# Loads and row splits moved to other places in a fused two-layer decoder kernel

### Which function is being tuned?

```python
# layer 0, per batch
x1 = norm(x + x @ (W * blockmask).T + b)       # "linear"; mask by 32x32 blocks
x2 = norm(x1 + attention(x1, ctx, ctx))        # 32 heads of 32, 8 key groups
rows = norm(x2 + slot_ffn(x2))                 # tables: aux_keys, aux_values, Wu1, Wq ...
# self attention over the 16-batch axis, grouped heads, then a projection
x4 = norm(rows + proj(attn(rows @ Wqkv.T)))
# layer 1, per batch
y = norm(x4 + attention(x4, ctx, ctx))
out = norm(y + experts(y, A_w, B_w, Wq_w, keys))  # 64 experts of rank 8, top 16
```

### What does the change do?

- At the start, the rows of batch 1 are loaded and split beside those of batch 0 (into `tT_hi`, `tT_lo`), and the first 16 of the 24 products of batch 1's first half are issued right behind batch 0's products. The tables go out on ScalarE's queue, two after each weight chunk; the update weights stay on the sync queue. Batch 0's keys are scaled, split and stored before its queries, and its first half of keys and values is loaded before the queries are stored.
- The identity is loaded once and kept for all three stages.
- The experts' weights get the buffers in which the self-attention stage kept its rows (`both`), and are loaded by the sync queue in six transfers at the end of that stage, after the last product with the rows and ahead of the last stores of `x4`.
- At the start of layer 1 the keys wait for batch 0's rows to land, only half of the keys and values go ahead of the queries, and TensorE no longer waits for the small loads before the first turn.

```diff
+        ident = io["ident_sb"]
-            a_hi, a_lo = sb("a_hi", [P, KT, BN], F32R), sb("a_lo", [P, KT, BN], F32R)
+            a_hi, a_lo = (x[:, 0:KT * BN].rearrange("p (k n) -> p k n", k=KT) for x in io["both"])
...
-            def load_tables():
+            def load_update():
                 sp.wait_ge(chunk_done, 2 * KT)
+                sp.wait_ge(split_x, 2)
...
-                for dst, src in tables:
-                    sp.dma_start(dst, src).then_inc(ld_tables, 16)
...
-                if first and on(3):
-                    if on(2):
+                if first and on(3) and t != -2:
+                    if t == -3:
+                        sp.dma_start(oT[:], io["xT"][1]).then_inc(ld_xt, 16)
+                    else:
                         sp.wait_ge(xt_free, w.next(xt_free))
                     sp.dma_start(xt[:], io["xT"][t + 3]).then_inc(ld_xt, 16)
+                if first and t == -1:
+                    sp.wait_ge(c_stored, w.next(c_stored, 64))
+                    load_keys(0, 0)
+                    load_values(0, 0)
                 if not first and t == -1:
-                    for h in range(2):
-                        load_keys(0, h)
-                    for h in range(2):
-                        load_values(0, h)
+                    sp.wait_ge(ld_x, 16)
+                    load_keys(0, 0)
+                    load_values(0, 0)
...
                 if first and t == -2:
-                    load_tables()
+                    load_update()
+                    store_keys(w, 0)
...
                     load_queries(t + 1, 0)
+                    if t == -1:
+                        load_keys(0, 1)
+                    if first and t == -1:
+                        load_queries(0, 1)
+                        load_values(0, 1)
...
                         first_linear(w)
+                        pe.wait_ge(split_x, w.next(split_x))
+                        pe.wait_ge(lin_read, 1)
+                        products(spare[0:S, :], (tT_hi, tT_lo), (w0_hi, w0_lo), slice(0, 512), KT, 0, HEADSTART)
...
-                if not first and t == -2:
-                    pe.wait_ge(small_in, 16 * len(small))
...
-                    if not first and (t, n) in ((1, 19), (2, 3)):
-                        pe.wait_ge((ld_a, ld_b)[t - 1], 16 * 8)
+                    if not first and (t, n) == (1, 19):
+                        pe.wait_ge(io["experts_in"], 16 * 6)
...
                     nc.scalar.copy(w0_hi[:, k, :], stage[(KT + k) % NST]).then_inc(chunk_hi, 1)
+                    for dst, src in tables[2 * k:2 * k + 2]:
+                        act.dma_start(dst, src).then_inc(ld_tables, 16)
...
-                    if not first and t in (0, 1) and n % 3 == 0 and n < 24:
-                        load_expert(t, n // 3)
...
+                    if first and (t, n) == (-2, 26):
+                        low_keys(w)
...
+            sp.wait_ge(expert_stored, 32 * 8)
+            sp.wait_ge(feat_ok, feat_count(GROUPS - 1, UNITS - 1, 1))
+            for chunks in (slice(0, 4), slice(4, 7), slice(7, 8)):
+                for dst, src in zip(io["both"], (io["expert_hi"], io["expert_lo"])):
+                    sp.dma_start(dst[:, D * chunks.start:D * chunks.stop].bitcast(F32),
+                                 src[:, chunks, :].rearrange("p m n -> p (m n)")).then_inc(io["experts_in"], 16)
             store_rows(1)
-            sp.wait_ge(expert_stored, 32 * 8)
```

More of the change, by code:

```diff
@@ L89, in token_stage @@
         spare = ctx.enter_context(nc.psum_tensor(f"L{layer}_spare", [P, 512], F32))
-        ident = sb("ident", [P, P])
+        ident = io["ident_sb"]
         nmask = sb("nmask", [P, T])
@@ L165, in token_stage @@
             res_ok, rscore_ok, top_ok, z_hi_ok, z_lo_ok = (s("res_ok"), s("rscore_ok"), s("top_ok"), s("z_hi_ok"), s("z_lo_ok"))
-            a_hi, a_lo = sb("a_hi", [P, KT, BN], F32R), sb("a_lo", [P, KT, BN], F32R)
+            a_hi, a_lo = (x[:, 0:KT * BN].rearrange("p (k n) -> p k n", k=KT) for x in io["both"])
             r_both = sb("r_both", [P, KT, 2, NE], F32R)
             scT, fold = sb("scT", [P, S]), sb("fold", [P, NE])
-            b_hi, b_lo = sb("b_hi", [P, 4, D], F32R), sb("b_lo", [P, 4, D], F32R)
+            b_hi, b_lo = (x[:, KT * BN:].rearrange("p (k n) -> p k n", k=4) for x in io["both"])
             sc = sb("sc", [P, NE])
@@ L183, in token_stage @@
             chunk_done, chunk_masked, chunk_hi = s("chunk_done"), s("chunk_masked"), s("chunk_hi")
-            ld_blocks, sums_ok, ld_tables, ld_bias, ld_u, u_split = (
-                s(n) for n in ("ld_blocks", "sums", "ld_tables", "ld_bias", "ld_u", "u_split"))
+            sums_ok, ld_tables, ld_bias, ld_u, u_split = (
+                s(n) for n in ("sums", "ld_tables", "ld_bias", "ld_u", "u_split"))
             rk_ok, rkT_ok, values_ok, u_val_ok, rr_ok = s("rk"), s("rkT"), s("values"), s("u_val"), s("rr")
@@ L198, in token_stage @@
             chunk_in = [s(f"chunk_in{i}") for i in range(NST)]
-            small = [(ident[:], io["ident"]), (nmask[0:S, :], io["mask"])]
+            small = [(blocks[:], io["blocks"]), (ident[:], io["ident"]), (nmask[0:S, :], io["mask"])]
             tables = [(wrT[:], io["wrT"]), (keysT[:], io["keysT"]), (wr[:], io["wr"]),
@@ L204, in token_stage @@
         else:
-            r_ok, r_hi_ok, ld_a, ld_b = s("r"), s("r_hi"), s("ld_a"), s("ld_b")
+            r_ok, r_hi_ok = s("r"), s("r_hi")
             rq, rkeysT = sb("rq", [16, D]), sb("rkeysT", [16, NE])
-            small = [(ident[:], io["ident"]), (rq[:], io["rq"]), (rkeysT[:], io["rkeysT"]), (nmask[0:S, :], io["mask"])]
+            small = [(rq[:], io["rq"]), (rkeysT[:], io["rkeysT"]), (nmask[0:S, :], io["mask"])]
         def live(t):
@@ L274, in load_queries, with store_keys @@
                                      qs[nb, part, h].rearrange("(r d) x -> d r x", r=NR)).then_inc(ld_kq[h], 16)
+            def store_keys(w, nb):
+                sp.wait_ge(c_lo_ok, w.next(c_lo_ok))
+                for part, src in ((0, c_hi), (1, c_lo)):
+                    for h in range(2):
+                        sp.dma_start(ks[nb, part, h], src[:, h, :].bitcast(F32)).then_inc(c_stored, 16)
             def load_weights():
@@ L312, in body @@
                         sp.wait_ge(k_free[1], w.next(k_free[1]))
-                    if first or t:
+                    if t:
                         load_keys(t, 1)
-                    load_queries(t, 1)
+                    if not first or t:
+                        load_queries(t, 1)
                 if on(1):
@@ L319, in body @@
                     store_queries(w, t + 1, 1)
[L320 to L324, removed]
+                if first and on(1) and t >= 0:
+                    store_keys(w, t + 1)
                 if first and on(2):
@@ L345, in body @@
                 if on(1):
-                    if first:
+                    if first and t >= 0:
                         sp.wait_ge(c_stored, w.next(c_stored, 64))
@@ L349, in body @@
                         sp.wait_ge(k_free[0], w.next(k_free[0]))
-                    if first or t >= 0:
+                    if t >= 0:
                         load_keys(t + 1, 0)
@@ L366, in body @@
                         sp.wait_ge(v_free[0], w.next(v_free[0]))
-                    if first or t >= 0:
+                    if t >= 0:
                         load_values(t + 1, 0)
+                    elif not first:
+                        load_values(0, 1)
             turns(sp, body)
@@ L435, in body @@
                     residual(w, 0)
-                if first and on(3):
+                if first and on(3) and t != -2:
                     pool.wait_ge(x_hi_ok, w.next(x_hi_ok))
+                    if on(2):
+                        pool.wait_ge(x_ok, t + 3)
                     p.tensor_tensor(x_lo[:], xt[:], x_hi[:].bitcast(F32), ALU.subtract).then_inc(split_x, 1)
                     pool.drain().then_inc(xt_free, 1)
+                    if t == -3:
+                        pool.wait_ge(x_hi_ok, w.next(x_hi_ok))
+                        p.tensor_tensor(tT_lo[:], oT[:], tT_hi[:].bitcast(F32), ALU.subtract).then_inc(split_x, 1)
             for one in stale:
@@ L545, in block_sums @@
             def block_sums():
-                pe.wait_ge(ld_blocks, 16)
+                pe.wait_ge(small_in, 16 * len(small))
                 pe.wait_ge(chunk_done, KT)
                 pe.matmul(turned[:, 0, 0:KT * 32], blocks[:], brow[:], start=True, stop=True).then_inc(sums_ok, 1)
-                pe.wait_ge(small_in, 16 * len(small))
             def slot_tables(n):
@@ L581, in router_keys @@
                 mm.then_inc(r_ok, 1)
+            HEADSTART = 16
             def linear(t, w, n, on):
@@ L587, in linear @@
                     pe.wait_ge(lin_read, w.next(lin_read))
+                left = (tT_hi, tT_lo) if t == -1 else (x_hi, x_lo)
                 if t == -2:
@@ L596, in linear @@
                         pe.wait_ge(ra_ok, t - 1)
```

(52 more changed lines are left out.)

### Where does the old version spend its time?

How to read it: one execution, slowest core, us unless ns; L and a number is a source line. 1 busy time by engine, 2 the same in 40 slices (tenths; PEclk the granted TensorE clock), 3 DMA queues, 4 the chain that set the end, 5 groups by cost and what they waited for, 6 DMA issues and landing times. The chain is left out here.

```text
span 3286.3 us, 67042 instructions
## 1 busy us (share of the span) xinstructions
PE 3090.8 (94%) x25912; PEld 2573.5 (78%) x25912; DVE 1837.1 (56%) x4632; ACT 1342.1 (41%) x3692; POOL 872.4 (27%) x751
## 2 busy tenths in 40 slices
PE   4999999996899999999999999999999689999997
PEld 3888888874688888888878888888887578888886
DVE  6788888886434433443253333333243468888885
ACT  2777777774211111111111111111111477777784
POOL 2222222212323332343235332443233001111110
PEclk8999999997799999999999999999999799999999
DMA  8777777762123212231144111221121775555551
GB/s 267 180 182 199 191 183 189 175 165 81 64 68 88 84 39 65 84 91 52 52 161 148 52 58 61 81 78 52 58 65 59 203 196 151 150 149 149 149 144 46
DMA packets 228350, 386.87 MB, mean 118 GB/s; under 512 B 56145, under 2 KB 177585, under 8 KB 228034
## 3 DMA queue, kind: packets, MB, share of 16 engines
q1 hardware_dynamic: 224978, 373.59, 41.2%
q10 hardware_dynamic: 3056, 8.99, 0.9%
HBM read 291.59 MB, written 90.91 MB: 116 GB/s over the span
## 5 line engine op out<-in xcount | busy, mean ns | idle before, releaser
L751 ACT ACTIVATE L_probs<-L_masked,L_least 112x375 f32<-112x375 f32 x1024 | 627.0, 614 | 114.6 <-DVE L_least L887 108.7
L887 DVE CUSTOM_DVE_ANT_0 L_masked<-L_scores,L_nmask 112x375 f32<-112x375 f32 x1024 | 551.5, 544 | 162.4 <-PE L_scores L482 126.3
L1449 PE MATMUL sa_banks<-sa_x_hi,sa_w_hi 128*128 128x480 f32 (+2 forms) x1536 | 559.2, 364 | 2.0 <-DVE sa_x_lo L1710 2.0
L487 PEld LDWEIGHTS L_turned<-L_ident,L_probs 112*125 112x125 f32 x3072 | 457.4, 190 | 124.0 <-issue 42.3
L1449 PE MATMUL sa_banks<-sa_x_hi,sa_w_lo 128*128 128x480 f32 (+2 forms) x1536 | 549.7, 358 | 0.0
L487 PE MATMUL L_turned<-L_ident,L_probs 112*125 112x112 f32 x3072 | 528.5, 281 | 22.1 <-DVE L_probsT L881 17.7
L1449 PE MATMUL sa_banks<-sa_x_lo,sa_w_hi 128*128 128x480 f32 (+2 forms) x1536 | 549.2, 358 | 0.0
L482 PE MATMUL L_scores<-L_krep,L_qrep 128*112 128x376 f32 x1024 | 418.9, 410 | 10.9 <-DMA L_qrep<-query_parts 9.0
L746 ACT COPY L_probsT<-L_turned 125x336 f32<-125x336 f32 x768 | 336.3, 438 | 166.3 <-PE L_turned L487 161.3
L1751 DVE TENSOR_TENSOR sa_acc<-sa_acc,sa_banks 128x512 f32<-128x512 f32 x224 | 154.1, 688 | 416.8 <-PE sa_banks L1508 416.8
L1508 PE MATMUL sa_banks<-sa_p_hi,sa_o_hi 128*128 128x512 f32 x896 | 365.4, 408 | 0.0
(11 more groups left out here) (293 smaller groups left out, 5085.0 us busy)
## 6 DMA issues: line engine op xcount, KB each, us to landing
L_qrep<-query_parts SPq DMA_DIRECT2D x256, 224.0 KB, 6.2
sa_raw<-in_wqkvU_dram SPq DMA_DIRECT2D x96, 512.0 KB, 3.5
L_krep<-ctx_parts SPq DMA_DIRECT2D x256, 188.0 KB, 4.3
sa_raw<-in_wprojU_dram SPq DMA_DIRECT2D x64, 512.0 KB, 3.5
query_parts<-L_qT_hi SPq DMA_DIRECT2D x64, 224.0 KB, 9.0
query_parts<-L_qT_lo SPq DMA_DIRECT2D x64, 224.0 KB, 10.0
L_xcur<-x SPq DMA_DIRECT2D x32, 448.0 KB, 4.7
L_val<-in_ctx_dram SPq DMA_DIRECT2D x64, 187.5 KB
```

The costliest lines, as they stand in the source:

```text
L487: mm = pe.transpose(turned[0:TC, m % 2, S * j:S * j + S], probs[0:S, m % 4, TC * j:TC * j + TC], ident[0:S, 0:S])
L751: nc.scalar.activation(probs[0:S, e % 4, :], masked[0:S, e % 4, :], ACT.Exp, bias=least[0:S, e:e + 1], scale=-1.0, accum_out=rsum[0:S, e:e ...
L887: v.tensor_tensor_reduce(out=masked[0:S, n % 4, :], in0=scores[0:S, (NH * t + n) % 3, 0:T], in1=nmask[0:S, :], scale=1.0, scalar=HUGE, op0 ...
L1449: mm = pe.matmul(feat[u % 2][i][:, 0:t.stop - t.start], a[:, u % 2, k, :], b[:, k, t], start=(n == 0), stop=(n == 3 * KT - 1))
```

### What were the times without the change?

| | |
|---|---|
| median of 3 runs | 3288.41 us (3285.53 to 3290.49) |
| profiled execution | 3288.13 us |
| span in the trace | 3286.3 us |
| mean granted TensorE clock | 0.971 of full speed |
| TensorE matmul busy | 3090.8 us, 94% |
| VectorE busy | 1837.1 us, 56% |
| ScalarE busy | 1342.1 us, 41% |
| GpSimd busy | 872.4 us, 27% |

### Did it help?

The kernel now needs 1.0% less time.

| | before | changed |
|---|---|---|
| median | 3289.36 us (3285.53 to 3290.49, 4 runs) | 3256.26 us (3252.67 to 3261.61, 4 runs) |
| ratio | | 0.990, 95% interval 0.9884 to 0.9916 |
| profiled execution | 3288.13 us | 3261.61 us |

The change makes the kernel 33 us faster by the medians; 3265 us with a range of 3254 to 3278 was forecast. The two profiled executions stand 26.5 us apart.

A forecast was written before the change was run, and what follows sets the result against it. The prediction took TensorE to bound the kernel nearly everywhere except the start and the seam into layer 1. It summed 3288 us less 7 at the start less 16 at the seam to 3265 us, range 3254 to 3278.

The forecast's parts named there:

- 7 us at the start: Start of the kernel: early products and sooner queries, less costs, sum to 6 to 8 us saved, likeliest 7.
- 16 us at the seam into layer 1: Seam into layer 1: sooner first turn, shorter queries' wait and moved experts together save about 16 us.
- take 5 to 6 us off the way to batch 1's norm: Start: 16 products issued early fill TensorE's first gap of 6.46 us and save some 5 to 6 us.
- let the queries land sooner too: Start: with tables out of their way and keys loaded before, queries nearly land sooner as needed; no separate size.
- set 2 us against this: Start: costs of about 1 us for rows ahead of the block mask and 1 us for keys' low part on VectorE.
- about 1 us was forecast for the extra rows: Start: rows loaded ahead of the block mask cost about 1 us.
- 1 to 3 were forecast: Seam: first turn waits for the rows of x4 alone, not the mask's landing, an estimated 1 to 3 us sooner.
- 3 to 4 forecast: Seam: queries' wait of 6.2 us shrinks by 3 or 4, as half the keys and values no longer go first.
- 10 to 13 us forecast for the experts: Seam, layer 1: moving the experts' 16 pieces to a stretch with idle DMA engines gives 10 to 13 us back.
- the one wait of 8.8 us: TensorE's wait during the experts' 16 pieces, taken to be keys and queries queued behind the experts.
- The rival on the slow side: Weight chunks starve at the start, late experts' transfers hold back x4's last stores: some 3298 us; slower by over 0.2%: 0.03.

### Why the forecast held, and what it was wrong about

The forecast was 3288 us less 7 us at the start less 16 us at the seam into layer 1; the kernel lost 33 us. Side and range held, with the time near the low end, and one term of the measured sum was not in it at all.

**The main cause.** Two parts make nearly all of the gain: added alone to the kernel before, they give 3262.45 us against 3291.94, 29.5 of the 33 us. One is a wait of GpSimd for VectorE (16.0 us when added alone). The other is loading the experts' weights in the stage before (some 13 us more). What the rest of the change adds is not clear of noise.

**The missing term: a wait that speeds up the engine waited for.** The diff lets GpSimd's subtraction of the low part of the next rows start only when VectorE has normed the batch ahead (`pool.wait_ge(x_ok, t + 3)`). I read the diff for loads and products and passed over this line as mere ordering. Put alone into the kernel before, it takes the time from 3290.73 to 3274.74 us; taken out of the changed kernel, it costs 13.3 us. The rows that show it were in the trace of before: the norm took 2.68 us a time, of the same shape as the other norm in the batch, which took 0.81 us, and in its timeline it began within 0.01 us of GpSimd's 2.12 us subtraction and ended 0.55 us behind it. With the wait it takes 0.81 us, GpSimd's operation is no slower (2.12 and 2.11 us), and the period of a batch falls by 0.80 us, over nearly all of 16 batches. VectorE is busy 56% of the span before, but in layer 0 it is at 8 tenths; of the 1.9 us that each norm lost, 0.8 us reached the period.

The Trainium skill, page "SBUF — State Buffer", section "Who interferes with whom", says that GpSimd's only SBUF ports are VectorE's second pair, that `tensor_scalar` can run in a mode that takes both pairs, and that whoever issues first holds the shared pair for the whole instruction while the other blocks. The trace nearly agrees: the norm, issued 0.01 us behind, took the length of GpSimd's operation and 0.55 us more, where a norm of 0.81 us that stood still all that time would have ended 0.81 us behind. That the mode is what delays it, and not something else in running side by side, is taken from the page; the runs show that it is the running side by side.

**What was luck.** The changed kernel without that wait took 3269.53 us. So the parts of which the forecast spoke gave some 20 us, of 23 forecast, and the 13 us of which it did not speak went the same way and still fell inside the range. That the range held with them is luck.

**The start, forecast 7 us, came to 3.5 at the first score.** The forecast let 16 early products of batch 1 fill TensorE's first idle time and take 5 to 6 us off the way to batch 1's norm, let the queries land sooner too, and set 2 us against this. These terms give 3 to 4 us and not the 6 to 8 us that it named, and that 3.5 us were measured is not the early products' doing. The step that failed is that they would bring the first score forward. Without them the kernel took 3252.86 us, as fast as with them; batch 1's normed rows were turned at 66.86 us against 63.69 us with them, so they are worth 3.2 us there, but the first score came at 67.79 us against 68.42 us. It waits for the queries to come back from DRAM. With the wait of GpSimd alone these rows were turned 1.9 us earlier than before and the first score still came at 71.62 us (71.95 us before); with all of the change but that wait it came at 68.07 us. So the 3.5 us belong to the moved loads, of which the forecast said only that with them the queries would nearly land sooner. The sync queue's timeline shows half of it. Before, then changed (start us, us, what):

```profile
61.90 1.76 SPq L256 DMA_DIRECT2D L_krep<-ctx_parts  x4
63.78 1.78 SPq L273 DMA_DIRECT2D L_qrep<-query_parts  x4
```

```profile
49.12 2.00 SPq L256 DMA_DIRECT2D L_krep<-ctx_parts  x4
...
62.02 1.75 SPq L273 DMA_DIRECT2D L_qrep<-query_parts  x4
```

The queries' loads stood behind the keys' loads before, and the keys' loads had waited 4.9 us for the keys to be stored; with the keys loaded ahead the queries' loads went out 1.8 us earlier, and from there to the first score it took 6.4 us instead of 8.2. Which of the moves (tables on another queue, keys ahead, fewer bytes ahead) shortened the second part was not tried. Against them stands that the weights came later: VectorE's last low part of the weights began at 36.00 us before and at 37.67 us changed, 1.7 us where about 1 us was forecast for the extra rows.

That the 3.5 us reached the end is not shown. The last turn of outputs of layer 0 (TensorE's turning of a batch's attention outputs) came at 758.35 us in the changed kernel and at 757.85 us with the wait alone. The kernel with the experts' weights put back into layer 1, whose layer 0 is that of the changed kernel, came there at 753.39 us: its last 54 us up to that turn were granted a mean clock of 1.00, the changed kernel's last 58 us one of 0.94. Executions differ here by more than the start is worth.

**The seam, forecast 16 us, came to about 15.** Up to the first score of layer 1 it gained 3.6 us (the difference of the two traces grew from 14.9 to 18.5 us). The first turn waits 13.1 us for the rows of `x4` where it waited 17.0 us for the mask, 3.9 us less where 1 to 3 were forecast; the keys and values, which went out right behind these rows before, now wait until the rows have landed, and no run separates the two. The next wait for rows grew by 0.9 us. The queries' wait shrank by 2.1 us (3 to 4 forecast), 0.7 us of it ahead of the first score. From there to the third batch's turn of outputs it gained 11.3 us (67.3 to 56.0 us), within the 10 to 13 us forecast for the experts. But I named the wrong victim for the one wait of 8.8 us: not keys and queries queued behind the experts but the token rows for the residual sum. VectorE waits for them in its own order between two heads, and stood 11.7 us before; scores, exponentials and TensorE followed, and the 8.8 us that TensorE showed was booked to a VectorE copy. VectorE's waits or the queue's timeline would have told: that one load landed 19.7 us after its issue before and 6.5 us after it changed. Its issue, before and then changed:

```profile
2643.64 5.54 SPq L341 DMA_DIRECT2D L_xcur<-x  x1
```

```profile
2623.94 0.31 SPq L350 DMA_DIRECT2D L_xcur<-x  x1
```

With the experts loaded in layer 1 again and all else as changed, the kernel took 3276.48 us, 20 us more, with two such waits (20.0 us), and the stretch to the third turn took 80.0 us. With the experts moved and the old order of keys, values and queries kept, it took 55.7 us, as in the changed kernel. So it is the experts' move that pays there; the new order pays at most some 3 us ahead of the first score (1824.8 us from the last turn of layer 0 against 1827.7 us with the old order), and it is good only with the experts out of the way.

**The rival on the slow side did not come.** At the start the weights came 1.7 us later, and no more. The experts' last transfer was issued at 2503.31 us and landed 21.0 us later, at 2524.3 us; the first of the last stores of `x4` was issued at 2525.54 us, 14.7 us earlier than before and so about as far ahead as the last turn of layer 0 (14.9 us).

**What the trace does not give to the change.** At the last turn of outputs of layer 1 the changed kernel was 30.6 us ahead, at the end of the span 26.5 us. The 20 us from that turn on, before and then changed; the third column from the end is the granted clock, and the count behind the first busy time is TensorE's matmuls:

```profile
3249.39:3269.39 20.00, 15.29 (x82) 11.12 (x81) 10.86 (x27) 2.20 (x5) 2.85 (x5) 1.00 0.07 23
```

```profile
3218.83:3238.83 20.00, 16.99 (x69) 12.52 (x67) 9.88 (x26) 1.67 (x4) 2.85 (x5) 0.74 0.07 23
```

In the changed kernel's execution the clock stood at its lower level (1.2 GHz) for part of these 20 us (0.86 in the first ten, with TensorE busy 7.37 us, and 0.63 in the next ten), and TensorE did 69 matmuls; in that of the kernel before it stood at the upper level (2.4 GHz) throughout, and TensorE did 82. From that turn to the end both do 97 matmuls, in 36.9 us before and 41.0 us changed. The change does not touch this tail. It took 41.0 us in the profiled kernel with the wait alone too, and 37.9 to 38.3 us in the other four that were profiled. I read it as a difference between executions and part of the 9 us over which the runs of the changed kernel spread; it was not tried by itself.

### What carries over to other kernels?

Compare one operation of one shape across its uses: a norm that takes 2.68 us in one place and 0.81 us in another may have something beside it, and moving that (here by a wait, where the other engine had time) can be worth more than the loads: 13 to 16 us here, where the experts' loads brought some 13. When a wait falls beside a burst of DMA, ask each engine for its own waits before naming the transfer that came late; the engine that shows the idle time may be two steps away. Filling an idle stretch pays only if the work filled in stands on the way to what ends the next one.

### What was not expected of the hardware?

- A float32 `tensor_scalar` of VectorE over 112x1024 in SBUF took 0.81 us when a GpSimd subtraction of 2.1 us was held back until it was done, and 2.68 us when that subtraction had started 0.01 us ahead; GpSimd's operation took 2.11 to 2.12 us either way.
- The issue of one load of 448 KB on the sync queue itself took 5.5 us where the experts' transfers from the other queue filled the DMA engines (8.8 and 6.9 us in two other kernels that loaded them there), and 0.3 us where they did not. Not every issue beside these transfers was long: the same load for the batch ahead took 0.8 us.
